# A state-space loop on eight cores: decays in PSUM, four scans instead of one, all drive products on GpSimd

## The edit

The decays go to PSUM banks 0 to 3, one bank for each channel tile and one copy of each. The scan becomes four, one for each tile, each starting from zero, so the zero column goes. GpSimd makes all drive products, in two instructions a step (in four for the first state). One bank pair (6 and 7) takes the turned state; bank 5 takes all value projections, one half a step, and bank 4 stays the sum. VectorE's addition of the state before stands between the second and the third scan, and ScalarE's work is ordered anew. The value projections of the last steps are no longer after the loop.

```diff
@@ GpSimd
-            for n in range(NS):
+            def drives(n, tiles):
                 if n < 2:
-                    pool.wait_ge(a_du, pool_tiles(n))
+                    pool.wait_ge(a_du, tiles.stop)
+                else:
+                    pool.wait_ge(a_scan, (n - 2) * ET + tiles.stop)
                 pool.wait_ge(a_B[n // B_CHUNK], 16)
-                need(pool, a_scan, n - 1)
-                tiles = pool_tiles(n)
-                nc.gpsimd.tensor_tensor(drive[:, n % 2, 0:tiles], du[:, 0:tiles, :],
-                                        bc(Brow[:, n, :].unsqueeze(1), [P, tiles, S]), ALU.mult
-                                        ).then_inc(a_drive_pool, 1)
+                nc.gpsimd.tensor_tensor(drive[:, n % 2, tiles], du[:, tiles, :],
+                                        bc(Brow[:, n, :].unsqueeze(1), [P, tiles.stop - tiles.start, S]), ALU.mult
+                                        ).then_inc(a_drive, tiles.stop - tiles.start)
+            for t in range(ET):
+                drives(0, slice(t, t + 1))
+            for n in range(1, NS):
+                for t in range(0, ET, 2):
+                    drives(n, slice(t, t + 2))
@@ ScalarE
             def weigh_state(n):
                 act.wait_ge(a_turn, (n + 1) * TT + 1)
                 need(act, a_ysum, n)
-                nc.scalar.activation(ysc[:, (n + 1) % 2, :], bank[2 * (n % 2)][:, :], ACT.Copy,
+                nc.scalar.activation(ysc[:, (n + 1) % 2, :], bank[STATE_BANK][:, :], ACT.Copy,
                                      scale=xdT[:, 0, DR + NS + n:DR + NS + n + 1]).then_inc(a_ysc, 1)
...
+            def decays(n, t):
+                if n:
+                    act.wait_ge(a_scan, (n - 1) * ET + t + 1)
+                else:
+                    delta_ready(act, t)
+                nc.scalar.activation(bank[t][:, :], delta[:, t, :], ACT.Exp,
+                                     scale=aneg[:, t * NS + n:t * NS + n + 1]).then_inc(a_decay, 1)
...
-            for n in range(NS):
-                need(act, a_scan, n - 1)
-                for t in range(ET):
-                    if n == 0:
-                        delta_ready(act, t)
-                    e = nc.scalar.activation(decay[:, n % 2, t, 1:], delta[:, t, 1:], ACT.Exp,
-                                             scale=aneg[:, t * NS + n:t * NS + n + 1])
-                e.then_inc(a_decay, 1)
...
+            for t in range(ET):
+                decays(0, t)
+            act.wait_ge(a_turn, 1)
+            nc.scalar.activation(ysc[:, 0, :], bank[STATE_BANK][:, :], ACT.Copy).then_inc(a_ysc, 1)
+            value_out(0)
+            for n in range(NS - 1):
+                if n:
+                    weigh_state(n - 1)
+                for t in (0, 1):
+                    decays(n + 1, t)
+                value_out(n + 1)
+                for t in (2, 3):
+                    decays(n + 1, t)
+            weigh_state(NS - 2)
@@ VectorE
-            dve.wait_ge(a_du, ET)
-            drive_rest(0)
...
             for n in range(NS):
-                dve.wait_ge(a_decay, n + 1)
-                dve.wait_ge(a_drive_pool, n + 1)
-                dve.wait_ge(a_drive_dve, n + 1)
-
                 need(dve, a_turn, n * TT if n >= 2 else 0)
-                nc.vector.tensor_tensor_scan(state[:, n % 2].rearrange("p t s -> p (t s)"),
-                                             decay[:, n % 2].rearrange("p t s -> p (t s)"),
-                                             drive[:, n % 2].rearrange("p t s -> p (t s)"),
-                                             0.0, ALU.mult, ALU.add).then_inc(a_scan, 1)
-                if n + 1 < NS:
-                    drive_rest(n + 1)
...
+                for t in range(ET):
+                    dve.wait_ge(a_decay, n * ET + t + 1)
+                    dve.wait_ge(a_drive, n * ET + t + 1)
+                    nc.vector.tensor_tensor_scan(state[:, n % 2, t, :], bank[t][:, :], drive[:, n % 2, t, :],
+                                                 0.0, ALU.mult, ALU.add).then_inc(a_scan, 1)
+                    if t == 1:
+                        if n:
+                            add_state(n - 1)
...
             add_state(NS - 1)
@@ TensorE
             for n in range(NS):
...
+                if n + 1 < 2 * NP:
+                    half_values(n + 1)
+                sum_state(n - 1)
+                for t in range(ET):
+                    pe.wait_ge(a_scan, n * ET + t + 1)
+                    for j in range(TT):
+                        if t == 0:
+                            pe.wait_ge(a_y if j else a_ysc, n + 1)
+                        i = nc.tensor.transpose(bank[STATE_BANK + j][:, t * P:(t + 1) * P],
                                                 state[:, n % 2, t, T + j * P:T + (j + 1) * P], ident[:, :])
-                    i.then_inc(a_turn, 1)
...
-            for n in (NS - 2, NS - 1):
-                sum_state(n)
-            for i in range(V_LATE, 2 * NP):
-                half_values(i)
+                        if t == ET - 1:
+                            i.then_inc(a_turn, 1)
+            sum_state(NS - 1)
```

More of the change, by code:

```diff
@@ L33 @@
 CONVOLVED = (0, 1, 3, 2)
-def pool_tiles(n):
-    return 3 if n else 2
 FFN_ORDER = (1, 0)
@@ L78 @@
 V_FIRST = 6
[L79 to L91, removed]
+VALUE_BANK, SUM_BANK, STATE_BANK = 5, 4, 6
 def need(eng, sem, count):
@@ L216, in build @@
     ysc = sb("ysc", [P, 2, DI])
-    decay = sb("decay", [P, 2, ET, S])
     drive = sb("drive", [P, 2, ET, S])
@@ L225, in build @@
     u = sb("u", [P, ET, S])
-    assert sb.at <= middle - (V_EARLY + 1) // 2 * 4 * ST * HW
+    assert sb.at <= middle - 4 * ST * HW
     zgate = xn
@@ L293, in build @@
      a_xdps, a_xdbl, a_dt, a_abs, a_relu, a_exp, a_one, a_lost, a_rl, a_ln, a_delta, a_du, a_xdTps, a_xdT, a_relu_act, a_Bout,
-     a_decay, a_drive_pool, a_drive_dve, a_scan, a_turn, a_tap, a_y, a_ysc, a_ysum, a_gated, a_x) = (
+     a_decay, a_drive, a_scan, a_turn, a_tap, a_y, a_ysc, a_ysum, a_gated, a_x) = (
         sem("a_" + s) for s in
@@ L297, in build @@
          "xdps", "xdbl", "dt", "abs", "relu", "exp", "one", "lost", "rl", "ln", "delta", "du", "xdTps", "xdT", "relu_act",
-         "Bout", "decay", "drive_pool", "drive_dve", "scan", "turn", "tap", "y", "ysc", "ysum", "gated", "x"))
+         "Bout", "decay", "drive", "scan", "turn", "tap", "y", "ysc", "ysum", "gated", "x"))
     a_delta_pool = sem("a_delta_pool")
@@ L490, in _ @@
             nc.gpsimd.memset(minus_half[:, :], -0.5).then_inc(zeroed, 1)
-            for s in range(2):
-                nc.gpsimd.memset(decay[:, s, :, 0:1], 0.0).then_inc(zeroed, 1)
             nc.gpsimd.memset(ones_col[:, :], 1.0).then_inc(zeroed, 1)
-            pool.wait_ge(zeroed, 6)
+            pool.wait_ge(zeroed, 4)
             nc.gpsimd.affine_select(out=ident[:, :], in_=ident[:, :], compare_op=ALU.not_equal, fill=1.0, base=0,
@@ L662, in convolved @@
                     nc.scalar.activation(u[:, t, :], u[:, t, :], ACT.Silu).then_inc(a_u, 1)
-            act.wait_ge(zeroed, 6)
+            act.wait_ge(zeroed, 4)
             for i in range(3):
@@ L717, in value_out @@
                     act.wait_ge(a_turn, TT)
-                nc.scalar.activation(raw_values(i // 2)[:, i % 2 * 2 * HW:(i % 2 + 1) * 2 * HW], bank[value_bank(i)][:, :],
+                nc.scalar.activation(raw_values(i // 2)[:, i % 2 * 2 * HW:(i % 2 + 1) * 2 * HW], bank[VALUE_BANK][:, :],
                                      ACT.Copy).then_inc(a_v, 1)
+            def decays(n, t):
[5 more added lines that the diff above has]
+                                     scale=aneg[:, t * NS + n:t * NS + n + 1]).then_inc(a_decay, 1)
             act.wait_ge(a_neg, 1)
             act.wait_ge(a_xdT, 1)
-            for n in range(NS):
-                need(act, a_scan, n - 1)
-                for t in range(ET):
-                    if n == 0:
-                        delta_ready(act, t)
-                    e = nc.scalar.activation(decay[:, n % 2, t, 1:], delta[:, t, 1:], ACT.Exp,
-                                             scale=aneg[:, t * NS + n:t * NS + n + 1])
-                e.then_inc(a_decay, 1)
[L731 to L738, removed]
+            for t in range(ET):
[12 more added lines that the diff above has]
+            weigh_state(NS - 2)
             nc.scalar.preload_act_table_set("silu_and_others")
@@ L742, in _ @@
             nc.scalar.activation(zgate[:, :, :], zgate[:, :, :], ACT.Silu).then_inc(a_zsilu, 1)
-            for n in (NS - 2, NS - 1):
-                weigh_state(n)
+            weigh_state(NS - 1)
             ffn_hi(2)
-            for i in range(V_LATE, 2 * NP):
-                value_out(i)
             def norm_hi(n, xT, i, o):
@@ L1030, in ffn_lo_rest @@
                 split_rest(nc.vector, t)
[L1033 to L1038, removed]
             def add_state(n):
@@ L1042, in add_state @@
                 dve.wait_ge(a_y, n + 1)
```

(46 more changed lines are left out.)

## The program it belongs to

```python
x_dbl = einsum('ke,bel->bkl', x_proj_w, u)            # u: (b, 512 channels, 512 positions)
Bm, Cm = x_dbl[:, 16:32], x_dbl[:, 32:48]             # 16 states
delta = softplus(einsum('er,brl->bel', dt_proj_w, x_dbl[:, :16]) + dt_proj_b[None, :, None])
A = -exp(A_log)                                       # (512, 16)

def step(state, xs):                                  # over the 512 positions
    d_t, B_t, C_t, u_t = xs
    state = state * exp(d_t[..., None] * A) + (d_t * u_t)[..., None] * B_t[:, None, :]
    return state, einsum('ben,bn->be', state, C_t)
_, ys = scan(step, state0, xs)
y = (moveaxis(ys, 0, -1) + D[None, :, None] * u) * silu(z)
...
k, v = ctx @ Wk, ctx @ Wv                             # the cross attention, later
```

## Where the time went without the edit

| | us |
|---|---|
| time, median of 3 runs (lowest, highest) | 508.17 (506.83, 508.99) |
| span of the profiled execution, slowest of 8 cores | 505.4 |
| spans of the eight cores | 496.1 to 505.4 |
| TensorE matmul busy | 395.5 (78%) |
| VectorE busy | 385.4 (76%) |
| GpSimd busy | 269.3 (53%) |
| ScalarE busy | 255.2 (51%) |
| share of the chain that ended last: VectorE, of it the scans | 42%, 18% |

### One profiled run, no edit

How to read it: one execution, slowest core, us unless ns; L and a number is a source line. 1 busy time by engine, 2 the same in 40 slices (tenths; PEclk the granted TensorE clock), 3 DMA queues, 4 the chain that set the end, 5 groups by cost and what they waited for, 6 DMA issues and landing times.

```text
span 505.4 us, 6166 instructions; the slowest of 8 cores (496.1 to 505.4 us)
## 1 busy us (share of the span) xinstructions
PE 395.5 (78%) x2236; PEld 326.1 (65%) x2236; DVE 385.4 (76%) x466; ACT 255.2 (51%) x398; POOL 269.3 (53%) x159
## 2 busy tenths in 40 slices
PE   5785457464844489888898898988988979779997
PEld 2235345343532357777787797987987769669996
DVE  2989999999999984645767968878778764954443
ACT  3466435353544424445647657757766665243330
POOL 1747545353535711788656656686786423706540
PEclk9877777889695579999999989999999989968888
DMA  8958000000000006464216262123230003333301
GB/s 214 311 185 224 2 0 0 0 1 0 1 0 0 0 7 181 132 183 166 64 42 170 68 202 67 61 62 84 64 141 27 0 1 126 125 126 125 126 1 42
DMA packets 9103, 42.08 MB, mean 83 GB/s; under 512 B 976, under 2 KB 1104, under 8 KB 7408
## 3 DMA queue, kind: packets, MB, share of 16 engines
q1 hardware_dynamic: 9072, 41.68, 26.7%
HBM read 41.12 MB, written 0.56 MB: 82 GB/s over the span
## 4 chain that ended last, share of the span: by engine, by line
DVE 42%; PE 32%; issue 9%; POOL 7%; ACT 6%; DMA 2%; SPq 1%; DVEq 0%; ACTq 0%; POOLq 0%
DVE state L1058 18%; PE bank L374 11%; PE bank L1687 8%; POOL f_w L518 3%; PE bank L1461 3%; ACT f_w L648 3%; POOL f_raw L512 2%; DMA f_raw<-ffn_w 2%; DVE c_kms L1114 2%; DVE c_max L1186 2%; DVE c_pT L1128 2%; DVE c_kss L1110 2%; PE bank L1497 2%; PE bank L1546 2%; DVE drive L1036 1%
## 5 line engine op out<-in xcount | busy, mean ns | idle before, releaser
L1058 DVE TENSOR_TENSOR_SCAN state<-decay,drive 128x2048 f32<-128x2048 f32 x16 | 106.9, 6682 | 0.1
L556 POOL TENSOR_TENSOR drive<-du,Brow 128x1536 f32<-128x1536 f32 (+1 forms) x16 | 59.0, 3691 | 65.1 <-DVE state L1058 63.3
L1461 PE MATMUL bank<-ident,state 128*128 128x128 f32 x128 | 26.5, 374 | 60.7 <-DVE state L1058 60.7
L1461 PEld LDWEIGHTS bank<-ident,state 128*128 128x128 f32 x128 | 20.8, 191 | 71.3 <-DVE state L1058 71.3
L728 ACT ACTIVATE decay<-delta,aneg 128x511 f32<-128x511 f32 x64 | 41.1, 711 | 46.1 <-DVE state L1058 44.6
L596 POOL TENSOR_TENSOR e_w<-e_raw,e_w 128x2048 fp32r<-128x2048 f32 (+1 forms) x9 | 40.8, 4532 | 36.0 <-ACT e_w L859 36.0
L1687 PEld LDWEIGHTS bank<-e_xT,e_w 128*128 128x128 f32 x384 | 51.3, 211 | 0.9 <-issue 0.2
L1687 PE MATMUL bank<-e_xT,e_w 128*128 128x256 f32 x384 | 51.7, 299 | 0.0
L402 POOL TENSOR_TENSOR c_w<-c_raw,c_w 128x1024 fp32r<-128x1024 f32 (+1 forms) x24 | 48.7, 2031 | 0.0
L591 POOL TENSOR_SCALAR c_p<-c_p,c_rsum 128x512 f32<-128x512 f32 x32 | 22.9, 729 | 31.6 <-DVE c_rsum L1198 31.6
L1497 PE MATMUL bank<-f_xT,f_w 128*128 128x256 f32 x264 | 34.1, 286 | 6.2 <-POOL f_w L518 6.2
(11 more groups left out here) (189 smaller groups left out, 939.0 us busy)
## 6 DMA issues: line engine op xcount, KB each, us to landing
e_raw<-expert_w SPq DMA_DIRECT2D x8, 1536.0 KB, 8.2
f_raw<-ffn_w SPq DMA_DIRECT2D x11, 768.0 KB, 5.0
c_raw<-attn_w SPq DMA_DIRECT2D x16, 512.0 KB, 3.7
Brow<-B_rows SPq DMA_DIRECT2D x4, 1024.0 KB, 9.7
c_raw<-attn_w SPq DMA_DIRECT2D x8, 256.0 KB, 3.2
v_w_first<-value_w SPq DMA_DIRECT2D x1, 1536.0 KB, 17.6
state<-x_gate SPq DMA_DIRECT2D x1, 1024.0 KB, 10.6
ctxT<-ctxT SPq DMA_DIRECT2D x2, 256.0 KB, 3.6
```

What stands on the lines that cost most here:

```text
L556: nc.gpsimd.tensor_tensor(drive[:, n % 2, 0:tiles], du[:, 0:tiles, :], bc(Brow[:, n, :].unsqueeze(1), [P, tiles, S]), ALU.mult).then_inc(a ...
L1058: nc.vector.tensor_tensor_scan(state[:, n % 2].rearrange("p t s -> p (t s)"), decay[:, n % 2].rearrange("p t s -> p (t s)"), drive[:, n % ...
L1461: i = nc.tensor.transpose(bank[2 * (n % 2) + j][:, t * P:(t + 1) * P], state[:, n % 2, t, T + j * P:T + (j + 1) * P], ident[:, :])
```

## Measured

The edit saved 9.2% of the run time.

The kernel takes 460.62 us (median of 4 runs, 459.42 to 461.18) against 508.58 us of before on the same chip: ratio 0.9076, 95% interval 0.9047 to 0.9105 (the quotient of the two medians is 0.9057, within it).

The account below looks back on a forecast made before the run. The prediction took VectorE, held up by GpSimd, to bound the state loop. From 52, 16 steps of 5.8 us end at 145, 37 us sooner; the loop's end gives 1 us: 508.2 - 38 is 470 us, range 462 to 481.

Parts of the forecast that it names:

- The main cause: State loop: scans with both operands in SBUF wait for GpSimd; with decays in PSUM they run beside it, 4.41 us a step.
- The rival on the slow side: State loop: a scan from PSUM still excludes GpSimd, 10.4 us a step, about 543 us; chance of slower 0.04.
- The sign that spoke against it: Loop before: the addition at 110.20, one operand in PSUM, took only 0.74 us beside GpSimd's drive product.
- The step that failed: State loop: one step taken as 5.8 us instead of 5.4, 16 steps ending the last scan at 145.
- the allowance of 0.4 us a step: State loop: one bank pair and one copy of each decay bank tie chains closely, so 5.8 us instead of 5.4.
- VectorE's own work: State loop: four scans and one addition of 0.74 us, without a drive product, about 5.4 us a step.
- the cost of four starts: Scans of the state loop: starting four raises each from 1.10 us to some 1.16 us.
- TensorE's share: State loop: TensorE's work is 5.6 us a step at the mixed clock of before, less when warm.
- The earlier start of the loop: First scan of the state loop: begins some 4 us earlier, at 52, needing only one tile of drive products.
- The end of the loop: After the last scan: only the last tile is left to turn, which gives 1 us.

## Review

### Why the prediction was right in its mechanism and wrong in its size

- **The main cause, as forecast.** The prediction read the trace before so: a scan with two operands in SBUF waits for GpSimd, one with an operand in PSUM does not. In the kernel before, the scan had both operands in SBUF and stood still while GpSimd made its drive products (7.00 us where it met a product, 4.41 us alone). With the decays in PSUM it doesn't: 64 scans take 1.18 to 1.21 us each, with GpSimd at work nearly all the time, and a step fell from about 8.07 to 5.12 us. On the chip of the experiments the kernel before takes 503.8 us and the changed one, by its ratio, 457.2 us; with the decays alone put back in SBUF it took 517.8 us (one run), 60.6 us more than the change and 14 us more than before. The Trainium skill, "SBUF — State Buffer", section "Who interferes with whom", says that a VectorE instruction with two SBUF inputs contends with a GpSimd instruction that reads SBUF; it calls this contention an exclusive lock, in which the order of issue decides who blocks. The traces agree in both directions: with the decays in SBUF a scan ended 1.08 us after the product that it met, and a product that began while a scan was at work took 3.13 us instead of 2.35.
- **What each part of the step gave.** In the middle of the loop before, a step is 8.18 us from start to start: 0.59 for the drive product, 0.66 for the addition, 6.93 for the scan.

```profile
117.78 0.66 DVE L1036 TENSOR_TENSOR drive<-du,Brow 128x512 f32<-128x512 f32 x1
118.37 0.74 DVE L1043 SCALAR_TENSOR_TENSOR y<-bank,xdT,y 128x512 f32<-128x512 f32 x1
119.03 7.01 DVE L1058 TENSOR_TENSOR_SCAN state<-decay,drive 128x2048 f32<-128x2048 f32 x1
125.96 0.66 DVE L1036 TENSOR_TENSOR drive<-du,Brow 128x512 f32<-128x512 f32 x1
```

After, the four scans take 4.48 and the addition 0.64. So of 3.06 us a step, 2.45 are the scan's and 0.59 the drive product's that left VectorE: about four fifths and one fifth.

- **The rival on the slow side**, that a scan from PSUM still excludes GpSimd (10.4 us a step, 543 us), did not come. The sign that spoke against it was right: the weighted addition, with one operand in PSUM, took 0.74 us beside a product in the kernel before. Its price was too high as well: with the decays in SBUF, where scans and products do exclude each other, a step took 9.03 us, since the addition lay beside a product.
- **The step that failed is a term of the sum: 5.8 us for a step, measured 5.12.** The forecast was 470 us, and 460.62 were measured. 16 x 0.68 = 10.9 us, and the last scan ended at 134.38 instead of the forecast 145. It has two parts. The larger one is the allowance of 0.4 us a step (6.4 us in all) for chains "tied closely" by one bank pair and one copy of the decays. Nothing of it was there: VectorE has no gap in the loop, and with four matmuls more a step for TensorE (0.87 us) the step stayed at 5.12 us and the kernel at 457.05 us, 0.9085 of before where the change alone has 0.9076. The smaller one is 0.28 us a step, by which VectorE's own work was put too high (5.4 us). Of it 0.16 is the cost of four starts: four scans of 1.16 us were forecast, and they follow one another every 1.12 us. Another 0.10 is the addition, taken at its duration of 0.74 us, where it moves the next scan by only 0.64 us; the rest is rounding. 4 x 1.12 + 0.64 = 5.12. The rows of before showed the overlap already: the addition started at 110.20 and the scan behind it at 110.86, 0.66 us for a row of 0.74.
- **TensorE's share was read at the clock of before**, as the prediction said of it: its sum of 5.6 us a step came from durations at a granted clock of 0.74, the mean over the loop before. In the loop after it was 0.96. The eight projection matmuls then took 1.89 us, the two of the sum 1.02 and the turning 24.3 / 16 = 1.52 (24.3 us for its 128 matmuls in the page after), together 4.4 us, less than VectorE's 5.12. Rows of the kernel before had the first two of these sizes in some of its steps already:

```profile
118.85 1.02 PE L1441 MATMUL bank<-ysc,ident 128*128 128x512 f32 x2
...
119.71 1.89 PE L1421 MATMUL bank<-v_w_first,ctxT 128*128 128x256 f32 x8
```

- **The earlier start of the loop was right**: 52.49 us against 52 forecast. **The end of the loop** was to give 1 us; it gave 0.4 us between the two slowest cores, which is not clear of the differences between cores.
- **The drive product that left VectorE** had no price of its own in the prediction. Taking it away was worth 0.59 us a step, but that is not what it costs in the changed kernel: put back there behind the scans, it cost 20.2 us in all, 1.39 us a step, as it has both operands in SBUF and waited for GpSimd (1.46 us instead of 0.66).
- **The split into four** was priced only by its starts, not by what it allows. With one scan of 2048 elements from PSUM the kernel took 500.4 us (one run), only 0.7% less than the 503.8 us of before: the scan itself was free of GpSimd (4.42 us), but VectorE stood 2.60 us a step for decays whose only copy it had just been reading. The two parts of the change need each other: beside the banks that the rest of the loop uses, PSUM has room for one copy, and one copy is enough only tile by tile.

### What to carry to other kernels

Where a VectorE instruction with two SBUF operands lasts longer beside a GpSimd instruction than alone, and by just the time that GpSimd still had to run, put one of its operands in PSUM; and look for a row of the same engine with a PSUM operand beside the same GpSimd work, which tells beforehand whether that will help. When the pace of one engine is forecast, take the distance between starts of rows in sequence, not the sum of their durations, and put a margin for "closely tied" chains into the range, not into the sum, unless a chain longer than the step can be written down from rows. A single buffer cost nothing where the work was cut so that one piece was refilled while the others were used; uncut, it cost 2.60 us in each step here.

### What the hardware showed that was not expected

- Cutting a scan in four is almost free: one of 2048 elements takes 4.42 us, four of 512 elements take 4.54 us. The Trainium skill, "DVE: opcode table, instruction layouts, handler registers and perf-mode slots", section "Datapath and trigger behaviour", says that the built-in scan runs at half throughput. The trace agrees as far as it goes: the weighted addition of 512 elements takes 0.71 us and a scan of as many 1.19 us.
- A scan that reads across four PSUM banks takes 4.423 to 4.424 us, the same as one that reads its decays from SBUF with GpSimd idle (4.41 and 4.42 us).
- TensorE's granted clock rose from 0.74 to 0.96 of 2.4 GHz in the loop (mean over the loop), that is, it was at the lower of its two levels, 1.2 GHz, for a far smaller part. The higher clock came together with shorter waits of TensorE; no run here takes the two apart. These are the views by window of before and after (window us, its length, busy us and instructions of PE, PEld, DVE, ACT and POOL, granted clock, share of the DMA engines, GB/s):

```profile
56.20:181.70 125.50, 67.89 (x236) 46.78 (x236) 125.45 (x47) 54.34 (x84) 57.76 (x15) 0.74 0.00 0
```

```profile
52.40:134.40 82.00, 62.90 (x278) 42.65 (x278) 81.98 (x81) 59.76 (x93) 73.37 (x33) 0.96 0.00 1
```

TensorE is busy 54% of the loop before and 77% of it after, and VectorE is busy without a gap in both: 125.45 of 125.50 us, of which, in the kernel before, some 2.6 us a step were waiting that counted as work.
